# Layer 0 experts: the output product of each pair as one plain fp32 matmul instead of three products of halves

## What was changed

The output product of a pair is one fp32 matmul on the raw weights and on `hid`. The high and low halves of the down weights and of `hid`, the operations that made them (ScalarE, GpSimd, VectorE) and their semaphores are gone. The load of a block of down weights now waits for the output products of the block that had its buffer, and TensorE waits for the load itself; the reuse of a `hid` buffer waits for `y_units`.

```diff
-        gh, gl, dh, dl = ([sb(f"{n}{r}", [P, PER_BLOCK, P], F32R) for r in range(WR)] for n in ("gh", "gl", "dh", "dl"))
+        gh, gl = ([sb(f"{n}{r}", [P, PER_BLOCK, P], F32R) for r in range(WR)] for n in ("gh", "gl"))
-        hh = [sb(f"hh{r}", [P, S], F32R) for r in range(R)]
-        hl = [sb(f"hl{r}", [P, S], F32R) for r in range(R)]
...
-                def load(name, raw, blk, split):
+                def load(name, raw, blk, used, each):
                     if blk >= WR:
-                        sp.wait_ge(s[split], blk - WR + 1)
+                        sp.wait_ge(s[used], (blk - WR + 1) * each)
...
-                        load("expert_gates", raw_g, blk, "gl_out")
+                        load("expert_gates", raw_g, blk, "gl_out", 1)
-                        load("expert_downs", raw_d, blk - LEAD // PER_BLOCK, "dl_out")
+                        load("expert_downs", raw_d, blk - LEAD // PER_BLOCK, "y_units", PER_BLOCK)
...
                 def output(w):
                     b, q = w // PER_BLOCK, w % PER_BLOCK
                     if q == 0:
-                        pe.wait_ge(s["dl_out"], b + 1)
-                    pe.wait_ge(s["hl_odd" if w % 2 else "hl_even"], w // 2 + 1)
-                    last = split_product(pe, k.bank(YB), (dh[b % WR][:, q, :], dl[b % WR][:, q, :]), (hh[w % R][:], hl[w % R][:]),
-                                         start=False, stop=(w == PAIRS - 1), skip=True)
+                        pe.wait_ge(s[f"down_in{b % WR}"], 16 * (b // WR + 1))
+                    pe.wait_ge(s["hid_done"], w + 1)
+                    last = pe.matmul(k.bank(YB), raw_d[b % WR][:, q, :], hid[w % R][:], start=False, stop=(w == PAIRS - 1),
+                                     skip_group_check=True)
...
-                def down_high(b):
-                    act.wait_ge(s[f"down_in{b % WR}"], 16 * (b // WR + 1))
-                    if b >= WR:
-                        act.wait_ge(s["y_units"], (b - WR + 1) * PER_BLOCK)
-                    act.activation(flat(dh[b % WR]), flat(raw_d[b % WR]), ACT.Copy).then_inc(s["dh_out"], 1)
-                def high(w):
-                    act.wait_ge(s["hid_done"], w + 1)
-                    if w >= R:
-                        act.wait_ge(s["y_units"], w - R + 1)
-                    act.activation(hh[w % R][:], hid[w % R][:], ACT.Copy).then_inc(s["hh_done"], 1)
...
                     if w >= R:
-                        v.wait_ge(s["hl_odd" if w % 2 else "hl_even"], (w - R) // 2 + 1)
+                        v.wait_ge(s["y_units"], w - R + 1)
...
-                def low(w):
-                    v.wait_ge(s["hh_done"], w + 1)
-                    v.tensor_tensor(hl[w % R][:], hid[w % R][:], hh[w % R][:].bitcast(F32), ALU.subtract).then_inc(s["hl_even"], 1)
```

More of the change, by code:

```diff
@@ L1266, in stage_experts_0 @@
         raw_g, raw_d = ([sb(f"raw_{n}{r}", [P, PER_BLOCK, P]) for r in range(WR)] for n in "gd")
-        gh, gl, dh, dl = ([sb(f"{n}{r}", [P, PER_BLOCK, P], F32R) for r in range(WR)] for n in ("gh", "gl", "dh", "dl"))
+        gh, gl = ([sb(f"{n}{r}", [P, PER_BLOCK, P], F32R) for r in range(WR)] for n in ("gh", "gl"))
         act_h = [sb(f"act_h{r}", [P, S]) for r in range(RA)]
         hid = [sb(f"hid{r}", [P, S]) for r in range(R)]
-        hh = [sb(f"hh{r}", [P, S], F32R) for r in range(R)]
-        hl = [sb(f"hl{r}", [P, S], F32R) for r in range(R)]
         yT = sb("yT", [P, S])
         names = ("w_split step zTr xh_ready xl_ready logits sig_in sig ptr ct_out sh_h sh_act "
-                 "gate_in0 gate_in1 gate_in2 down_in0 down_in1 down_in2 gh_out gl_out dh_out dl_out "
-                 "h_done c_done act_done hid_done hh_done hl_even hl_odd y_units y_all y_out y_tok")
+                 "gate_in0 gate_in1 gate_in2 down_in0 down_in1 down_in2 gh_out gl_out "
+                 "h_done c_done act_done hid_done y_units y_all y_out y_tok")
         s = {n: k.sem("f0_" + n) for n in names.split()}
@@ L1292, in gate_block @@
             return g if step_number % PER_BLOCK == 0 and g < BLOCKS else None
-        def down_block(step_number):
-            b = (step_number - LEAD) // PER_BLOCK
-            return b if step_number % PER_BLOCK == 2 and step_number > LEAD and 1 <= b < BLOCKS else None
         STEPS = PAIRS + LEAD + LAG
@@ L1321, in gate_low @@
                     pool.tensor_tensor(gl[g % WR][:], raw_g[g % WR][:], gh[g % WR][:].bitcast(F32), ALU.subtract).then_inc(s["gl_out"], 1)
-                def down_low(b):
-                    pool.wait_ge(s["dh_out"], b + 1)
-                    pool.tensor_tensor(dl[b % WR][:], raw_d[b % WR][:], dh[b % WR][:].bitcast(F32), ALU.subtract).then_inc(s["dl_out"], 1)
-                def low(w):
-                    pool.wait_ge(s["hh_done"], w + 1)
-                    pool.tensor_tensor(hl[w % R][:], hid[w % R][:], hh[w % R][:].bitcast(F32), ALU.subtract).then_inc(s["hl_odd"], 1)
                 layernorm_pool(k, pool)
@@ L1335, in _ @@
                         gate_low(gate_block(w))
[L1336 to L1341, removed]
             @block.tensor
@@ L1437, in _ @@
                         gate_high(gate_block(w))
[L1438 to L1441, removed]
                     if w == LEAD - EARLY + 1:
@@ L1452, in _ @@
                         act.activation(act_h[w % RA][:], k.bank(HB[w % len(HB)]), ACT.Silu).then_inc(s["act_done"], 1)
-                    if 0 <= w - LEAD - 1 < PAIRS:
-                        high(w - LEAD - 1)
                 residual_scalar(act)
@@ L1517, in _ @@
                 assert step.count[0] == ROUTING_STEPS, step.count[0]
[L1519 to L1523, removed]
+                for w in range(PAIRS):
+                    weigh(w)
                 residual_vector(v)
```

## What the kernel has to compute

```python
x = x + _L0_ffn_ref(_layernorm(x, axis=-1), ...)

def _L0_ffn_ref(...):          # NUM_EXPERTS = 160, TOP_K = 8, HIDDEN = 128, INTER = 64
    logits = x @ router_w.T + expert_bias[None, :]
    probs = jax.nn.sigmoid(logits)
    top_w, top_idx = jax.lax.top_k(probs, TOP_K)
    top_w = top_w / (jnp.sum(top_w, axis=-1, keepdims=True) + 1e-09) * ROUTED_SCALE
    combine = zeros((T, NUM_EXPERTS)).at[jnp.arange(T)[:, None], top_idx].set(top_w)
    h1 = jax.nn.silu(jnp.einsum('th,eih->eti', x, w_gate))
    h1w = h1 * combine.T[:, :, None]
    routed = jnp.einsum('eti,ehi->th', h1w, w_down)
    shared = jax.nn.silu(x @ w_gate_shared.T) @ w_down_shared.T
    return (routed + shared).reshape(B, S, H)
```

## Where the time went without the edit

| what | us |
|---|---|
| time before, median of 3 runs (480.58 to 483.16) | 482.83 |
| span of the profiled execution, slowest core (core 4) | 480.1 |
| spans of the 8 cores | 470.0 to 480.1 |
| PE busy over the span | 380.2 (79%) |
| DVE busy | 325.1 (68%) |
| ACT busy | 290.5 (61%) |
| POOL busy | 264.5 (55%) |

### Its profile

How to read it: one execution, slowest core, us unless ns; L and a number is a source line. 1 busy time by engine, 2 the same in 40 slices (tenths; PEclk the granted TensorE clock), 3 DMA queues, 4 the chain that set the end, 5 groups by cost and what they waited for, 6 DMA issues and landing times. The chain is left out here.

```text
span 480.1 us, 6905 instructions; the slowest of 8 cores (470.0 to 480.1 us)
## 1 busy us (share of the span) xinstructions
PE 380.2 (79%) x2124; PEld 271.1 (56%) x2124; DVE 325.1 (68%) x748; ACT 290.5 (61%) x613; POOL 264.5 (55%) x336
## 2 busy tenths in 40 slices
PE   0394778999999947487999999999836677577696
PEld 0273665766666525465677777776524455445685
DVE  5669856777765238667698666667958877264696
ACT  2375656677665115365998888886623778445472
POOL 3599365555544043214599778777851435294063
PEclk9998589999999969868999999999976989979799
DMA  7241000000000000215022222211024000000000
GB/s 167 54 55 31 3 0 1 0 2 1 1 2 1 1 0 0 68 27 172 22 89 87 90 87 87 68 44 45 1 62 201 1 1 2 0 1 1 2 1 11
DMA packets 13160, 17.87 MB, mean 37 GB/s; under 512 B 3580, under 2 KB 7108, under 8 KB 13124
## 3 DMA queue, kind: packets, MB, share of 16 engines
q1 hardware_dynamic: 13124, 17.43, 12.9%
HBM read 17.29 MB, written 0.13 MB: 36 GB/s over the span
## 5 line engine op out<-in xcount | busy, mean ns | idle before, releaser
L1465 DVE TENSOR_TENSOR f_hid<-f_act_h,ps 128x512 f32<-128x512 f32 x80 | 53.5, 684 | 27.9 <-PE ps L1359 19.1
L474 POOL TENSOR_SCALAR a_prob<-a_prob,a_rsum 128x130 f32<-128x130 f32 (+1 forms) x64 | 33.4, 541 | 47.3 <-DVE a_rsum L728 47.3
L1452 ACT ACTIVATE f_act_h<-ps 128x512 f32<-128x512 f32 x80 | 47.4, 602 | 17.9 <-PE ps L250 17.6
L594 ACT ACTIVATE a_prob<-a_sc,a_nmax 128x130 f32<-128x130 f32 (+1 forms) x64 | 35.8, 560 | 32.6 <-DVE a_nmax L717 32.2
L1329 POOL TENSOR_TENSOR f_hl<-f_hid,f_hh 128x512 fp32r<-128x512 f32 x40 | 53.1, 1333 | 3.7 <-ACT f_hh L1424 3.7
L1424 ACT ACTIVATE f_hh<-f_hid 128x512 fp32r<-128x512 f32 x80 | 50.0, 629 | 8.2 <-DVE f_hid L1465 7.9
L248 PE MATMUL ps<-f_hh,f_dh 128*128 128x512 f32 x80 | 45.7, 571 | 0.4 <-POOL f_hl L1329 0.3
L717 DVE CUSTOM_DVE_ANT_0 a_sc<-ps,a_bias 128x130 f32<-128x130 f32 (+1 forms) x64 | 30.0, 491 | 20.5 <-PE ps L250 14.3
L1321 POOL TENSOR_TENSOR f_gl<-f_raw_g,f_gh 128x512 fp32r<-128x512 f32 x20 | 28.1, 1403 | 28.4 <-ACT f_gh L1410 28.4
L1469 DVE TENSOR_TENSOR f_hl<-f_hid,f_hh 128x512 fp32r<-128x512 f32 x40 | 38.9, 972 | 6.5 <-ACT f_hh L1424 5.1
L1602 POOL TENSOR_SCALAR a_prob<-a_prob,a_rsum 128x256 f32<-128x256 f32 (+1 forms) x32 | 18.3, 586 | 30.9 <-DVE a_rsum L1649 30.9
(11 more groups left out here) (363 smaller groups left out, 1099.9 us busy)
## 6 DMA issues: line engine op xcount, KB each, us to landing
f_raw_g<-in_expert_gates SPq DMA_DIRECT2D x20, 256.0 KB, 2.9
f_raw_d<-in_expert_downs SPq DMA_DIRECT2D x20, 256.0 KB, 2.7
f_dense<-in_dense_pairs SPq DMA_DIRECT2D x4, 768.0 KB, 8.5
a_qn<-in_L_attn_w_q SPq DMA_DIRECT2D x1, 512.0 KB, 6.5
a_kn<-in_L_attn_w_kv SPq DMA_DIRECT2D x1, 512.0 KB, 9.1
a_vv<-in_L_attn_w_kv SPq DMA_DIRECT2D x1, 512.0 KB, 10.0
a_vv<-in_L_attn_w_out SPq DMA_DIRECT2D x1, 512.0 KB, 6.1
x_resid<-in_x SPq DMA_DIRECT2D x1, 256.0 KB, 3.6
```

Of the source, the lines that this page charges most:

```text
L474: last = pool.tensor_scalar(prob[:, h % RP, i, 0:keys(i)], prob[:, h % RP, i, 0:keys(i)], rsum[:, h % RP, i:i + 1], 0.0, ALU.mult, ALU.add)
L594: act.activation(prob[:, r, i, 0:keys(i)], sc[i][:], ACT.Exp, scale=-1.0, bias=nmax[:, r, i:i + 1], accum_out=sums[:, r, i:i + 1]).then_in ...
L1452: act.activation(act_h[w % RA][:], k.bank(HB[w % len(HB)]), ACT.Silu).then_inc(s["act_done"], 1)
L1465: v.tensor_tensor(hid[w % R][:], act_h[w % RA][:], k.bank(CB[w % len(CB)]), ALU.mult).then_inc(s["hid_done"], 1)
```

## Expected

TensorE was taken to bound the loop over expert pairs: 482.8 us, plus 12 us for 57 full steps growing 0.21 us each, less 0.5 us for the tail, gave 494.3 us; predicted 494, range 489.5 to 499.

## Timing with the edit

Slower: a run takes 1.8% more time than it did.

| | before | changed |
|---|---|---|
| time, median (lowest to highest), us | 483.00 (480.58 to 483.64), 4 runs | 491.57 (488.82 to 493.34), 4 runs |
| ratio, 95% interval | | 1.0185 (1.0142 to 1.0229) |
| span of the profiled execution, slowest core, us | 480.1 | 487.1 (its time was 488.82) |
| PE / DVE / ACT / POOL busy, us | 380.2 / 325.1 / 290.5 / 264.5 | 396.8 / 286.7 / 239.6 / 182.8 |

The change makes the kernel 8.6 us slower by the medians, 6.9 to 11.1 us by the interval. Three engines lost work (DVE 38 us, ACT 51, POOL 82), and one gained it, PE 17 us. Some executions of every kernel fall in a slower state of the chip, with a lower granted clock on one die; the medians given for the experiments take in every run, the ratios, intervals and ranges leave these out.

A forecast was written before the change was run, and what follows sets the result against it.

The forecast's parts named there:

- TensorE paces the loop: Loop over expert pairs: TensorE is busy 20.00 of 20.00 us, and seven matmul starts of 0.23 us make a 1.61 us step.
- The size of the fp32 product: Output product on TensorE: one fp32 matmul takes 0.86 to 0.96 us, taken as 0.90, 0.21 us more than three starts.
- The tail: The 16 steps without the hidden product and the last six outputs: even, or gives back half a microsecond.
- The later loads: Down weights' loads are released some eight steps later; a load lands in 2.7 us, under two steps, so there is slack.
- The copies and subtractions are off the path: Two ScalarE copies and two subtractions taken from the loop: what they give back shows only in gaps.

## Afterwards

### Why the prediction was right, and which of its steps missed

The forecast was 494 us with a range of 489.5 to 499, slower with 0.93. Measured were 491.57 us against 483.00, ratio 1.0185 (1.0142 to 1.0229).

**The main cause.** TensorE paces the loop over expert pairs, and one plain fp32 matmul of 128x512 holds it for 0.86 us where three fp32r matmuls (the format of the high and low halves) hold it for 0.68 to 0.69. A full step went from 1.61 to 1.79 us. With this product alone put into the kernel before, all copies, subtractions, waits and loads in place, the loop took 125.2 us in the mean of the cores, with the whole change 125.1, and before 115.5; the times were 491.28 and 491.57 us, each 1.02 of the kernel before beside it.

**"TensorE paces the loop": held.** It was read off one stretch in which TensorE was busy for 20.00 of 20.00 us at a granted clock of 1.00 while all other engines had gaps. With the copies and subtractions taken away and the three fp32r matmuls kept, a full step stayed at 1.61 us; with one of the three alone it fell to 1.17, so nothing else stood close behind.

**The size of the fp32 product: too high by 0.04 us.** The forecast bounded it by 0.86 and 0.96 us from two records of 589 and 693 ns, and took 0.90. It is 0.86: each of its two instructions takes 0.43 us, the 0.59 us of its record less the 0.16 us by which it overlaps with the next. The spare 0.10 us in the second record of the sample does not recur: all 160 records of the product in the changed kernel lie between 590 and 595 ns. What it was in the sample, a product with 64 rows of weights, was not looked into. The 57 full steps grew by 57 x 0.173 = 9.9 us, not 12. That is most of the overshoot. The Trainium skill, page FP8 and Floating Point Precision, section TensorE Precision Notes, says that true fp32 takes four passes through the array. The trace agrees in kind: 0.86 us is four times 0.215, close to the 0.227 us from start to start of fp32r matmuls in a row; it records two instructions for a product, not four.

**The tail: right in its number, not in its working.** Forecast was "even, or gives back half a microsecond" for the 16 steps without a hidden product and the last six outputs, and the sum took the half microsecond. But its own terms, 1.13 us a step instead of 1.10 and 5.4 us instead of 5.5, make 0.4 us more, not 0.5 less. Measured, the 16 steps took 17.3 us instead of 17.6, 1.08 us each, and the last outputs 7.08 us instead of 7.15: TensorE set their pace, as said, and they came out shorter because the product costs 0.86 us and not 0.90.

**The later loads: harmless, as said, but with less slack than said.** ScalarE now waited 13 times, 12.1 us in all, for gate weights queued behind the down weights (before: once, 2.2 us). With five buffers for the raw down weights in place of three, so that their loads go out as early as before, one wait of 2.6 us was left, and the loop still took 125.0 us.

**"The copies and subtractions are off the path": wrong ahead of the loop.** The forecast looked at the loop alone. In the stage's front, from its first transposes to its first combine product, VectorE works out the routing weights and TensorE will soon wait for them. There the first subtraction for the down weights ran on GpSimd right behind one for the gate weights. On five of eight cores of the kernel before these two fell beside VectorE's last four conversions, which took 2.8 us instead of 0.70, and the front took 26.5 to 26.8 us. With only this split moved six steps later, no core was over 25.5 us. The down weights' share of a long front is 1.7 us: with the gate weights' subtraction alone beside the conversions, as on 16 cores of five other kernels, the front took 25.0 us in the mean, and with both, on nine cores, 26.7. The rest of the difference to the 23.2 to 23.5 us of the changed kernel is the gate weights' subtraction, which the change left alone. That it fell beside the last conversions on none of the eight cores in the profile of the changed kernel is luck of that profile as far as the runs tell: with five buffers for the down weights it did on four.

The Trainium skill, page SBUF — State Buffer, section SBUF: two separate sides, says that VectorE and GpSimd share one pair of ports as an exclusive lock, held for a whole instruction, when VectorE's instruction runs in a mode that uses two ports, or has two inputs in SBUF beside a GpSimd instruction that reads SBUF. The trace agrees as to the whole instruction: of the four conversions two take 0.24 us as ever and two 1.31 and 1.30 us, and these two end 0.11 us behind the ends of the two subtractions (1.34 and 1.25 us). A shared bandwidth would have slowed the conversions beside a subtraction, not held one of them to its end. In which mode the conversions run, no trace shows.

**What stays open.** The front gives back 2.0 us in the mean of the cores of one profile, about 1.0 of it by the down weights' subtraction (1.7 us on five of eight cores). Yet the fp32 product alone, which gives nearly nothing back there (front 25.0 us), came out at the same time as the whole change. The three stages behind took 1.8 us more in the profile of the changed kernel; they are the same code and vary between cores of one profile by up to 5.3 us. Over all seven profiles they took 128.2 us in the mean on the 31 cores with a short front and 126.8 on the 25 others, so that part of a front's gain seems lost again behind it; by what was not tested. The kernel that kept the three fp32r matmuls and lost the copies and subtractions became 8.3 us faster, 4.3 at the lower end of its interval; its loop, last outputs and front explain 5.0.

### What to carry to other kernels

Where TensorE paces a loop, count its time, not its instructions: one fp32 matmul is one line of code and costs 0.86 us, three split ones cost 0.68 to 0.69 us, and freeing 171 us of work on three other engines brought nothing back in the loop. Time a part from records that run back to back; the spacing of starts, not the recorded duration, is what a product costs. Judge a helper at each place where it runs: one that is free in a loop can stand beside the one chain that another engine waits for.

### What the runs showed of the hardware

A plain fp32 matmul (128x128 weights, 512 columns) is recorded as two instructions of 0.59 us which follow each other at 0.43 us, at a granted clock of 1.00. One fp32r matmul with new weights each time follows another at 0.227 to 0.23 us, so an fp32 product costs 3.7 to 3.8 fp32r matmuls.

VectorE's small conversions (128x160, fp32 to bf16, four in a row) took 0.70 us alone, 1.80 us beside one GpSimd subtraction of 1.26 us, and 2.84 us beside two; for each subtraction a single one of the four is held up to its end, at 1.3 us instead of 0.24. Four subtractions of VectorE of the same size (two inputs) took 1.05 us alone and 2.0 to 2.2 us beside one of GpSimd. The Silu of ScalarE showed nothing of this kind: 602 ns in the mean in the kernel before and 598 in the changed one, whose GpSimd has 82 us less to do.

After 3.2 us in which TensorE had nothing to do, in the front, its granted clock fell from 1.00 to half (0.61 over the next 3 us), and its matmuls followed each other at 0.43 us in place of 0.23. What that costs can be read from the fronts with one subtraction beside the conversions, where TensorE waited 2.2 to 2.3 us: on the six cores where the granted clock was 1.00 over the next 3 us the front took 24.4 us, on the ten where it was 0.58 to 0.75 it took 25.3 to 25.5.
